# First cross attention scored with 64-row tiles of two heads in turn, and the local layers' norm clamp moved from VectorE to ScalarE

**Profile.** One profiled execution on the slowest core, in us unless ns is written; L12 is line 12 of the kernel. 1 busy time (PEld: TensorE's weight loads), 2 busy tenths in 40 slices (PEclk: granted clock), 3 DMA queues, 4 the chain that ended last, 5 costly groups with the idle time before them and its releaser, 6 DMA issues. The chain is left out here.

```text
span 1512.1 us, 45069 instructions
## 1 busy us (share of the span) xinstructions
PE 1309.4 (87%) x18000; PEld 950.7 (63%) x18000; DVE 1106.1 (73%) x2646; ACT 906.0 (60%) x2191; POOL 766.8 (51%) x759
## 2 busy tenths in 40 slices
PE   6999978899999999999999999997782697997765
PEld 5777735666666666666666666666571375885442
DVE  3566668999898999899889989986354144795645
ACT  6888744566676666666666666665471253337840
POOL 3333347787778777877777787775103200004000
PEclk9999999999999999999999999999896597997867
DMA  4000032222233224222422232231010000000000
GB/s 180 1 1 1 1 110 66 63 62 57 55 98 95 56 58 116 77 57 59 135 56 61 78 111 59 62 82 39 28 64 0 0 1 25 1 1 1 1 1 14
DMA packets 68320, 76.96 MB, mean 51 GB/s; under 512 B 14864, under 2 KB 62992, under 8 KB 67600
## 3 DMA queue, kind: packets, MB, share of 16 engines
q1 hardware_dynamic: 68112, 74.07, 16.9%
HBM read 26.31 MB, written 0.52 MB: 18 GB/s over the span
## 5 line engine op out<-in xcount | busy, mean ns | idle before, releaser
L1049 POOL TENSOR_TENSOR arena<-arena,small 128x512 f32<-128x512 f32 x96 | 100.1, 1043 | 179.7 <-DVE small L932 179.7
L906 DVE TENSOR_TENSOR arena<-banks,rotary 128x512 f32<-128x512 f32 x192 | 131.7, 686 | 34.4 <-ACT arena L767 22.6
L704 PE MATMUL banks<-arena 64*64 64x32 f32 x6144 | 112.7, 220 | 43.3 <-ACT arena L817 34.7
L797 ACT ACTIVATE arena<-banks 128x512 f32<-128x512 f32 x96 | 57.4, 597 | 143.4 <-PE banks L655 143.1
L1024 POOL TENSOR_TENSOR arena<-arena 128x512 f32<-128x512 f32 x96 | 122.5, 1276 | 37.5 <-DVE arena L908 37.5
L704 PEld LDWEIGHTS banks<-arena 64*64 64x64 f32 x6144 | 100.4, 134 | 57.8 <-ACT arena L817 44.3
L1029 POOL TENSOR_TENSOR arena<-arena 128x512 f32<-128x512 f32 x96 | 122.3, 1274 | 0.4 <-DVE arena L908 0.4
L505 POOL TENSOR_TENSOR arena<-arena,small 128x512 f32<-128x512 f32 x64 | 66.5, 1040 | 104.6 <-DVE small L437 104.6
L618 PE MATMUL banks<-slot,z 128*128 128x512 f32 x192 | 101.6, 611 | 7.4 <-DVE arena L908 3.5
L719 PE MATMUL banks<-arena,slot 128*128 128x128 f32 x768 | 104.6, 279 | 2.2 <-ACT arena L825 1.9
L1036 POOL TENSOR_TENSOR arena<-arena,small 128x512 f32<-128x512 f32 x96 | 100.3, 1045 | 1.8 <-ACT small L805 1.8
(11 more groups left out here) (311 smaller groups left out, 3537.3 us busy)
## 6 DMA issues: line engine op xcount, KB each, us to landing
arena<-arena SPq DMA_DIRECT2D x576, 64.0 KB, 2.0
slot<-in_pack_dram SPq DMA_DIRECT2D x28, 339.5 KB, 3.5
arena<-arena SPq DMA_DIRECT2D x288, 32.0 KB, 1.9
slot<-in_pack_dram SPq DMA_DIRECT2D x2, 2713.5 KB, 9.0
slot<-in_pack_dram SPq DMA_DIRECT2D x1, 3333.0 KB, 11.0
slot<-in_pack_dram SPq DMA_DIRECT2D x1, 2316.5 KB, 10.6
slot<-in_pack_dram SPq DMA_DIRECT2D x4, 337.0 KB, 3.8
slot<-in_pack_dram SPq DMA_DIRECT2D x7, 158.0 KB
```

The lines of the kernel that those rows point to most:

```text
L704: made = e.matmul(m.bank[PB if x else VB][y * DH:(y + 1) * DH, to:to + WINDOW], v[rows, i, k, :], pT[rows, at:at + WINDOW], start=True, st ...
L906: e.tensor_tensor(rot, made, cos, ALU.mult)
L1049: e.tensor_tensor(p, p, stretch(m.local_small[u % 4][:, 16:24], SPAN), ALU.subtract).then_inc(s["lowered"], 1)
```

**Old kernel.**

| what | value |
|---|---|
| median of 3 runs | 1514.07 us (1503.74 to 1523.89) |
| profiled execution, its own time | 1514.1 us |
| its span | 1512.1 us |
| TensorE (PE) busy | 1309.4 us, 87% |
| VectorE (DVE) busy | 1106.1 us, 73% |
| ScalarE (ACT) busy | 906.0 us, 60% |
| GpSimd (POOL) busy | 766.8 us, 51% |
| mean granted TensorE clock | 0.935 |

**Reference program.**

```python
# cross attention of layer 0
q = jnp.einsum('bnd,hde->bhne', query, Wq) + bq[None, :, None, :]
k = jnp.einsum('bmd,hde->bhme', key, Wk) + bk[None, :, None, :]
v = jnp.einsum('bmd,hde->bhme', value, Wv) + bv[None, :, None, :]
q = q / jnp.sqrt(jnp.asarray(q.shape[-1], q.dtype))
logits = jnp.einsum('bhne,bhme->bhnm', q, k)
logits = logits + -10000000000.0 * (1.0 - mask)
attn = jax.nn.softmax(logits, axis=-1)
ctx = jnp.einsum('bhnm,bhme->bhne', attn, v)
...
# local attention layer
def l2norm(t):
    return t / jnp.maximum(jnp.linalg.norm(t, axis=-1, keepdims=True), 1e-12)

def attn_layer(x, Wqkv, qs, ksc, Wo):
    ...
    q = l2norm(q) * qs
    k = l2norm(k) * ksc
    ...
    q = q * cos * scale + rotate_half(q) * sin * scale
    k = k * cos * inv + rotate_half(k) * sin * inv
    out = local_attention(q, k, v)
    ...
```

**Patch.** In the cross attention the queries are kept once, in one activation over 128 partitions, and each score matmul takes the 64 rows of one head, for the two heads in turn; the scores of a head go to the same bank as before. The zero fill of `x_qz` goes. In the local layers max(sum, 1e-24) on VectorE becomes Relu(sum - 1e-24) on ScalarE, and the Ln after it adds 1e-24 as its bias. Some lag names are split; SQUARE and VAR stand for 10, NORM for 11, KEEP and GATE2 for 12, KEEP2 and MIX for 13, as the names that they replace.

```diff
--- before.py
+++ after.py
@@ -127,8 +127,8 @@
         tables = [sb("rotary0", 4 * NT * DH), sb("rotary1", 4 * NT * DH)]
         self.tables = [t[:, :].rearrange("p (a k t d) -> p a k t d", a=2, k=2, t=NT) for t in tables]
         self.table_parts = [t[:, :].rearrange("p (a t d) -> p a t d", a=4, t=NT) for t in tables]
-        powers = sb("powers", 80)
-        self.minus_half, self.half, self.tiny = powers[:, 0:32], powers[:, 32:64], powers[:, 64:80]
+        powers = sb("powers", 64)
+        self.minus_half, self.half = powers[:, 0:32], powers[:, 32:64]
         for_batch = lambda name: (lambda t: [t[:, b * N:(b + 1) * N] for b in range(B)])(sb(name, B * N))
         self.x_all, self.ctx_all = sb("x", B * N), sb("ctx", B * N)
         self.x = [self.x_all[:, b * N:(b + 1) * N] for b in range(B)]
@@ -140,8 +140,8 @@
         self.z_lo = [z[0:DH, PAD:PAD + N] for z in zp]
         self.z_hi = [z[DH:P, PAD + 1:PAD + 1 + N] for z in zp]
         self.zs = [z[:, PAD:PAD + N] for z in zp]
-        eps = sb("eps", 2)
-        self.eps, self.eps_l2 = eps[:, 0:1], eps[:, 1:2]
+        eps = sb("eps", 4)
+        self.eps, self.eps_l2, self.floor, self.minus_floor = (eps[:, i:i + 1] for i in range(4))
         self.ident, self.mean, self.centre, self.band, self.tri, self.k, self.invk, self.headmask = (
             CONST(self.const, n) for n in ("ident", "mean", "centre", "band", "tri", "k", "invk", "headmask"))
         self.rotary = [CONST(self.const, n) for n in ("qcos", "kcos", "qsin", "ksin")]
@@ -155,7 +155,7 @@
             at[0] += cols * n
             return [arena[:, start + i * cols:start + (i + 1) * cols] for i in range(n)]
 
-        self.x_qz, self.x_kT, self.x_v = take(512, 2), take(256, 2), take(256, 4)
+        self.x_qT, self.x_kT, self.x_v = [q[:, 0:N] for q in take(512, 2)], take(256, 2), take(256, 4)
         self.x_e, self.x_pT, self.x_oT = take(1024, 3), take(1024, 2), take(256, 2)
         self.x_small = [small[:, 32 * i:32 * i + 16] for i in range(4)]
         self.x_bq = small[:, 128:128 + PAIRS]
@@ -194,7 +194,9 @@
 LAYER_UNITS = 4
 UNITS = DEPTH * B * LAYER_UNITS
 TURN, SCORE, SOFT, VALUE, OUT = 2, 3, 4, 5, 6
-CENTRE, VAR, RSTD, SCALE, GATES, GELU, OPEN, LAST, HIDE, MERGE, RENEW = 10, 10, 11, 11, 12, 13, 13, 13, 14, 14, 15
+CENTRE, SQUARE, VAR, RSTD, NORM, SCALE = 10, 10, 10, 11, 11, 11
+GATES, KEEP, GATE2, KEEP2, GELU, OPEN, MIX = 12, 12, 12, 13, 13, 13, 13
+LAST, HIDE, MERGE, RENEW = 13, 14, 14, 15
 ROTS, ES = 3, 3
 LOCAL_SLOTS = UNITS + RENEW - 3
 ZCOLS = 292
@@ -307,15 +309,16 @@
                      skip_group_check=True).then_inc(s["x_v_made"], 1)
         if 0 <= slot - 1 < UNITS0:
             u = slot - 1
-            qz = m.x_qz[u % 2].rearrange("p (t z n) -> p t z n", t=NT, z=2)
             e.wait_ge(s["x_qk_kept"], u + 1)
-            for z in range(2):
-                if u:
-                    e.wait_ge(s["x_masked"], 2 * u - 1 + z)
-                bank = m.bank[X_S[z]]
-                e.matmul(bank[:, 0:N], qz[:, 0, z, :], m.x_kT[u % 2], start=True, stop=True, skip_group_check=True)
-                e.matmul(bank[:, N:2 * N], qz[:, 1, z, :], m.x_kT[u % 2], start=True, stop=True,
-                         skip_group_check=True).then_inc(s["x_scored"], 1)
+            for t in range(NT):
+                for z in range(2):
+                    rows = slice(z * DH, (z + 1) * DH)
+                    if u and t == 0:
+                        e.wait_ge(s["x_masked"], 2 * u - 1 + z)
+                    made = e.matmul(m.bank[X_S[z]][:, t * N:(t + 1) * N], m.x_qT[u % 2][rows, t * P:(t + 1) * P],
+                                    m.x_kT[u % 2][rows, :], start=True, stop=True, skip_group_check=True)
+                    if t == NT - 1:
+                        made.then_inc(s["x_scored"], 1)
         if 0 <= slot - 4 < UNITS0:
             u = slot - 4
             b, pair = divmod(u, PAIRS)
@@ -385,15 +388,11 @@
         if slot < UNITS0:
             u = slot
             pair = u % PAIRS
-            qz = m.x_qz[u % 2].rearrange("p (t z n) -> p t z n", t=NT, z=2)
             bank = m.bank[X_QK]
             e.wait_ge(s["x_qk_made"], u + 1)
             if u >= 2:
                 e.wait_ge(s["x_scored"], 2 * u - 2)
-            for z in range(2):
-                rows = slice(z * DH, (z + 1) * DH)
-                e.activation(qz[rows, :, z, :], split(bank[rows, 0:N], NT), ACT.Identity, bias=m.x_bq[rows, pair:pair + 1],
-                             scale=0.125)
+            e.activation(m.x_qT[u % 2], bank[:, 0:N], ACT.Identity, bias=m.x_bq[:, pair:pair + 1], scale=0.125)
             e.activation(m.x_kT[u % 2], bank[:, N:2 * N], ACT.Identity, bias=bk[:, pair:pair + 1]).then_inc(s["x_qk_kept"], 1)
         if 0 <= slot - 1 < UNITS0:
             exps(slot - 1, 0)
@@ -418,7 +417,8 @@
 
 def dve_cross0(e, s, m):
     e.memset(m.minus_half, -0.5)
-    e.memset(m.tiny, 1e-24)
+    e.memset(m.floor, 1e-24)
+    e.memset(m.minus_floor, -1e-24)
     e.memset(m.eps, EPS)
     e.memset(m.eps_l2, EPS_L2)
     for z in m.z_pad:
@@ -484,8 +484,6 @@
 
 
 def pool_cross0(e, s, m):
-    for t in m.x_qz:
-        e.memset(t, 0.0)
     for t in m.kT:
         e.memset(split(t, UP)[:, :, 0:PAD], 0.0)
     for v in m.v64:
@@ -752,8 +750,8 @@
             pe_hidden(e, s, m, ended(slot, OPEN))
         if ended(slot, LAST) is not None:
             pe_last_hidden(e, s, m, ended(slot, LAST), min(slot - SCORE + 1, UNITS))
-        if ended(slot, GATES) is not None:
-            pe_last_gate(e, s, m, ended(slot, GATES))
+        if ended(slot, GATE2) is not None:
+            pe_last_gate(e, s, m, ended(slot, GATE2))
         if live(slot - TURN):
             pe_turn_key(e, s, m, slot - TURN)
         if ended(slot, MERGE) is not None:
@@ -799,8 +797,10 @@
 
 def act_norm(e, s, m, u):
     norm = m.local_small[u % 4][:, 0:16]
+    e.wait_ge(s["summed"], u + 1)
+    e.activation(norm, norm, ACT.Relu, bias=m.minus_floor).then_inc(s["clamped"], 1)
     e.wait_ge(s["clamped"], u + 1)
-    e.activation(norm, norm, ACT.Ln).then_inc(s["norm_logged"], 1)
+    e.activation(norm, norm, ACT.Ln, bias=m.floor).then_inc(s["norm_logged"], 1)
     e.wait_ge(s["norm_logged"], u + 1)
     e.activation(norm, norm, ACT.Exp, scale=-0.5).then_inc(s["norm_done"], 1)
 
@@ -866,8 +866,8 @@
             act_square_query(e, s, m, slot)
         if live(slot - SOFT):
             act_exp(e, s, m, slot - SOFT)
-        if ended(slot, GELU) is not None:
-            act_last_gate(e, s, m, ended(slot, GELU))
+        if ended(slot, KEEP2) is not None:
+            act_last_gate(e, s, m, ended(slot, KEEP2))
         if live(slot - TURN):
             act_query(e, s, m, slot - TURN)
         if live(slot):
@@ -875,10 +875,10 @@
             act_square_key(e, s, m, slot)
         if live(slot - VALUE):
             act_weights(e, s, m, slot - VALUE)
-        if ended(slot, GATES) is not None:
-            act_gates(e, s, m, ended(slot, GATES))
-        if ended(slot, CENTRE) is not None:
-            act_ln_start(e, s, m, ended(slot, CENTRE))
+        if ended(slot, KEEP) is not None:
+            act_gates(e, s, m, ended(slot, KEEP))
+        if ended(slot, SQUARE) is not None:
+            act_ln_start(e, s, m, ended(slot, SQUARE))
         if ended(slot, GELU) is not None:
             act_gelu(e, s, m, ended(slot, GELU))
         if live(slot - TURN):
@@ -914,8 +914,6 @@
     e.wait_ge(s["k_squared"], u + 1)
     e.tensor_reduce(sums[:, 0:UH], split(m.sq_q[u % 2], UH), AX.X, ALU.add)
     e.tensor_reduce(sums[:, UH:2 * UH], split(m.sq_k[u % 2], UH), AX.X, ALU.add).then_inc(s["summed"], 1)
-    e.wait_ge(s["summed"], u + 1)
-    e.tensor_tensor(sums, sums, m.tiny, ALU.max).then_inc(s["clamped"], 1)
 
 
 def dve_mask(e, s, m, u):
@@ -999,8 +997,8 @@
     for slot in range(LOCAL_SLOTS):
         if ended(slot, RENEW) is not None:
             dve_renew(e, s, m, ended(slot, RENEW))
-        if ended(slot, RSTD) is not None:
-            dve_xn(e, s, m, ended(slot, RSTD))
+        if ended(slot, NORM) is not None:
+            dve_xn(e, s, m, ended(slot, NORM))
         if live(slot - OUT):
             dve_residual(e, s, m, slot - OUT)
         if ended(slot, HIDE) is not None:
@@ -1013,8 +1011,8 @@
             dve_products(e, s, m, slot, 1)
         if live(slot - SCORE):
             dve_mask(e, s, m, slot - SCORE)
-        if ended(slot, OPEN) is not None:
-            dve_hidden(e, s, m, ended(slot, OPEN))
+        if ended(slot, MIX) is not None:
+            dve_hidden(e, s, m, ended(slot, MIX))
         if live(slot):
             dve_norm(e, s, m, slot)
```

**Effect.** The edit saved 3.1% of the run time.

The changed kernel takes 1468.05 us (median of 4 runs, 1466.33 to 1471.34), the kernel before 1516.46 us (4 runs): a ratio of 0.9692, 95% interval 0.9622 to 0.9761. The profiled execution took 1466.33 us, its span is 1464.2 us. That is 48 us off, where 67 had been forecast.

The account below looks back on a forecast made before the run. TensorE was taken to bound the first cross attention, and its 6% idle time to cap the cheap gain in the local layers. 1514 - 27 - 40 = 1447 us, 8 in 10 between 1422 and 1477.

Parts of the forecast that it names:

- both terms of the sum: The two savings taken off 1514 us: 27 us in the first cross attention and 40 us in the local layers.
- row tiles that do not pair: First cross attention: if 64-row tiles did not pair, only the 27 us would be lost, leaving 1474 us; no own chance.
- 27 us for the scores: First cross attention: a unit's eight score instructions, 1.72 us before, save 0.85 us in each of 32 units.
- That row tiles pair: Cross attention scores: 64-row tiles should pair, read from 6144 instructions in 82.4 us, 13 ns each.
- The masking of head 0: First cross attention: the masking still finds head 0 scored at the same moment as before.
- The local layers: 33 us against 40: Local layers: 4 to 5% of 830 us, about 40 us, gained by taking the clamp off VectorE.
- TensorE's idle 6%: Local layers: TensorE busy 281.61 of 300 us, so its idle time is all that can be won cheaply.
- the chain from sums to norm: Local layers: shrinks by about 0.65 us in each of 96 units; the resulting 62 us was not expected.
- the wait for the kept weights: Local layers: most of TensorE's idle time, the weights being late because ScalarE stood waiting for the clamp.
- The clamp stood behind GpSimd: Local layers: the clamp takes VectorE 896 ns, although once 174 ns, because it stands behind GpSimd.
- The rival of evicted tables: Local layers: Relu evicts the Ln and Exp table, costing up to 246 us, time near 1650; slower overall 0.04.

**Why the forecast time held but one of its terms was double the measured one.**

**The kernel gained 48 us, ratio 0.9692 (0.9622 to 0.9761), from two independent causes: 14 us because two heads' scores now run side by side in the first cross attention, and 33 us because the clamp left VectorE in the local layers.** The forecast was 1447 us with a range of 1422 to 1477; 1468.05 lies in it, near its upper end, as both terms of the sum were too large. Direction and both mechanisms were right. The whole time alone would not have shown that: it is near the 1474 us that was named for row tiles that do not pair, and only the stages tell the two apart.

**The term that failed: 27 us for the scores.** The forecast took the eight score instructions of a unit from 1.72 to 0.85 us and left everything around them alone. The rate was right: with the scores issued twice, eight further instructions added 0.87 us. But the scores used to have the same 128-row shape as their neighbours, and the change puts two changes of tile shape into each unit. From TensorE's timelines, per unit: the scores start 0.32 us after the start of the matmul ahead of them, 0.22 before the change (0.10 lost); from their start to the next projection pass 1.06 us where eight at 0.107 take 0.85 (0.21 lost); the projection then takes 0.63 us to the next product, 0.53 before the change (0.10 lost). That is 0.41 of the expected 0.87 us and leaves 0.46; the unit went from 5.51 to 5.03 us, 0.48, or 15 us over 32 units, and the stage ended 14.1 us earlier. With the projection moved out from between the scores and the value product, so that a unit has one change of shape less, 0.19 us a unit came back (5.03 to 4.84). The Trainium skill, TensorEngine Tiling (Array Packing), section Key Properties, says that changing the tiling mode drains TensorE; these rows agree, at 0.2 us a change here. A sign of it stood in the trace of the kernel before: the weight path idled 0.33 us ahead of each 64-column value product, put down to "issue" alone.

```profile
101.45 0.63 PEld L341 LDWEIGHTS banks<-arena 128*64 128x64 f32 x8 [0.33 <-issue]
```

**A reading that did not carry what was built on it.** That row tiles pair was taken from 6144 instructions of 64 columns in 82.4 us, said to be less than four column tiles alone would give. It is not: 82.4 us over 6144 are 13.4 ns, and 53 ns over 4 are 13.3. Pairing came true all the same, and was shown only afterwards, by the 0.109 us of a further 64-row instruction against 0.216 of a 128-row one (1.73 us for eight). The masking of head 0 was to begin at the same moment; it began 1.16 us after the first score matmul, not 1.07.

**The local layers: 33 us against 40.** The forecast took TensorE's idle 6% as the ceiling, not the 0.65 us by which the chain from sums to norm was to shorten in each of 96 units, and took most of the idle time for the wait for the kept weights (the softmax weights that ScalarE copies out of PSUM) behind a ScalarE held by the clamp. Both held. From the first to the last Exp of the norms TensorE was idle for 64.2 of 826.9 us before and for 34.7 of 793.4 after, so 29.5 of the 33.5 us came out of its idle time, and its wait for the kept weights fell from 33.3 to 6.1 us. With the clamp alone put back that wait was 36.3 us; with a VectorE instruction of the same cost that ScalarE does not wait for, 7.5. The term was a fifth too large, since 34.7 us of idle time stay. The chain was mis-sized as well: it shortened by 0.54 us (from 1.25 to 0.71 in the median), because the Relu takes 0.31 us, not 0.25, and the Ln, now with a bias read from SBUF, 0.31 instead of 0.22.

**What of the clamp mattered.** The forecast named VectorE's 0.9 us and ScalarE's wait together. The runs part them: with the clamp alone put back the norms of the local layers span 824.1 us, with a spare instruction of the same cost on VectorE that ScalarE does not wait for 808.5 us, without either 793.4 us. About half of the gain is VectorE's time, half is ScalarE's earlier release, less what the Relu costs; each figure is from one trace, and such stages scatter by up to 5 us.

**The clamp stood behind GpSimd.** This step was right: 174 ns at least, 933 ns in the median, for 16 columns. In the kernel before all 96 start while a GpSimd instruction is under way, and the 92 that are held up end 28 to 34 ns after it does. The Trainium skill, SBUF — State Buffer, section Who interferes with whom, has VectorE and GpSimd share a pair of ports that one of them holds at a time, and has a VectorE instruction with two SBUF inputs contend with a GpSimd instruction that reads SBUF; these ends agree with that. It is not a matter of two operands: with a clamp that reads one operand and an immediate the median was 934 ns too and the norms spanned 825.6 us, like the old clamp's 824.1. The same section has `tensor_scalar` among the operations that can take the shared pair and `tensor_reduce` as one that never contends on trn2; the held-up one-operand clamps, and the reductions just ahead of the clamp, which also start inside a GpSimd instruction and take 673 to 681 ns in all 96 units, agree.

**The rival of evicted tables** did not come about: no table load stands at the Relu's line or at those of the Ln and Exp behind it, and with Relu in place the local layers got shorter by 33 us.

Not tried: the kernel without any clamp, which would price the Relu itself.

**What to carry to other kernels.**

Price a block of narrower tiles by its own rate plus both of its edges: where neighbours have another shape, 0.4 us a block was lost here, half of the gain, and putting two blocks of unlike narrow shapes next to each other, instead of apart with full-size matmuls between them, won 0.19 us a unit back. Look for tiny elementwise VectorE instructions that take several times their shortest duration and end when a GpSimd instruction ends: moving this one to ScalarE won 33 us, and changing its form won nothing. Moving it paid twice, since ScalarE also waited for it. When an engine is relieved, cap the gain by the idle time of the busiest other engine.

**What was not expected of the hardware.**

- The order in which the two heads' 64-row matmuls are issued did not matter: 5.03 us a unit in turn, 5.05 us with four instructions of one head ahead of four of the other, and the last ones of the two heads started 13 ns apart in 31 of 32 units. The Trainium skill, TensorE: Matmul & The Clock Gate, section The mechanism, has matmuls start and end strictly in program order; these records show the heads side by side all the same, unless the build itself reorders them.
- A one-operand maximum of 128x16 was delayed as much as a two-operand one, 934 ns in the median each, and both ended about 0.03 us after the GpSimd instruction under way.
- A change of tile shape costs 0.2 us (0.41 us for two, 0.19 back for one fewer), less than the 0.33 us for which the weight path is shown idle ahead of it.
